# A two-layer attention and feed-forward kernel: attention steps group by group, squares taken from the PSUM bank, two normalisations on VectorE

## The chip, the cores and the metric

The kernel runs on the 8 cores of one Trainium2 chip. Each core takes 4 of the 32 batches and needs nothing from the others. The metric is the device time in microseconds of the slowest core, from one launch of the program; lower is better.

## What is computed

Four residual updates of x (32 batches, 64 positions, 512 channels), with a context of the same shape. Cut to what matters:

```python
x = x + _L0_xattn_ref(_layernorm(x), ctx, ctx, Wq, Wk, Wv, Wo, bo, g)   # linear attention, 8 heads of 64
x = x + _L0_ffn_ref(_layernorm(x), A, B, Wr, br)                        # 8 weighted low-rank experts, rank 16
x = x + _L1_xattn_ref(_layernorm(x), ctx, Wq, Wk, Wv, Wo, q_norm_w, k_norm_w)
x = x + _L1_ffn_ref(_layernorm(x), w_q, scales)                         # quantised 512 x 512 weights

# the end of _L0_xattn_ref: projected output, then a norm over its 64 channels
out = einsum('bcn,oc->bon', out, Wo) + bo[None, :, None]
norm = maximum(sqrt(sum(out * out, axis=1, keepdims=True)), 1e-12)
return out / norm * g * sqrt(64)

# _L1_xattn_ref: keys and values come from context and latents together
kv = concatenate([context, latents], axis=1)
q, k, v = latents @ Wq, kv @ Wk, kv @ Wv          # 32 query heads, 8 key heads of 128, 4 to a group
q, k = rms_norm(q, q_norm_w), rms_norm(k, k_norm_w)
out = softmax(q @ k.T / sqrt(128)) @ v
return out @ Wo
```

All values are float32.

## The kernel before

A core's 4 batches are two pairs, p=0 and p=1, of 128 rows each (two batches of 64 positions). Everything runs by pair: `xres[:, p, :]` holds the pair's residual stream.

**The small layers** (0 to about 105 us). For each pair: project queries and keys, exponents, transposes, a context product, `mix`, and `output`, which leaves the projected result in the PSUM bank `op0`. From there a chain of single steps leads to the second latent of the pair. In the order in which they hang on each other: `store_output` (ScalarE, bank to `obuf` with the bias), `square` (ScalarE, from `obuf`), `sum_squares` (TensorE), `bound_sum` (VectorE), `inverse_norm` (GpSimd), `widen` (ScalarE), `widen_norm` (TensorE), `first_residual` (VectorE, ends with the moments of y), `y_root` (GpSimd, four small operations of `inverse_root`), `normalise_y` (ScalarE), `transpose_y`, `copy_y`, `router_and_low`, `router_logits`, `router_exp`, `scale_low`, `transpose_low`, `copy_low`, `ffn_output`, `second_residual` (VectorE, ends with the moments of z), `z_root` (GpSimd), `normalise_z` (ScalarE), `transpose_z` (TensorE), `z_high` (ScalarE) and `z_low` (VectorE). The last two write z as a high and a low part into `latent_t`; only then can attention use the pair.

Beside this, the keys and values of the context are made for all 8 groups of heads (`context_project`, `context_evacuate`, `context_root`, `context_values`, `context_scale`, `context_keys`); they do not depend on x.

**The attention** (to about 262 us). 16 steps: 8 groups times 2 pairs. The table `AT_STEP` says which group and pair step i is; before, it starts (0,0), (1,0), (0,1), (1,1) and goes group by group from group 2 on. Step i is `keys_values` and `queries` (TensorE, each as three products of high and low parts), `evacuate` and `square_queries` (ScalarE), `key_root` and `query_root` (GpSimd), `scale_keys` and `scale_queries` (VectorE), `transpose_keys`, `transpose_queries`, their copies, `scores`, `max_scores`, `exp_scores`, `normalise_probs` (GpSimd), `transpose_probs`, `attend` and `output_project`, which `add_output` adds to `xres`.

The weights of a group come by DMA in two halves; `kq_high` (ScalarE) and `kq_low` (GpSimd) make the high and low part of each of four pieces of 768 columns, `wo_high` (ScalarE) and `wo_low` (VectorE) the same for the output weights. `keys_values` of a group's first step waits for two low pieces, `queries` for all four. SyncE's queue sends the first output weights and group 1 only after the moments of y of both pairs (`ystats_ready`), since they land in `obuf`.

**The last feed-forward** (from about 260 us) dequantises its weights, multiplies and stores.

**What sets the order.** Nothing is scheduled at run time: each engine runs through its own table, `PE_ORDER`, `ACT_ORDER`, `POOL_ORDER` and `DVE_ORDER`, strictly in sequence. A step is a function with its semaphore waits at its head; an engine that waits holds everything behind it. Names in the rows: `normalised` is the tile of `normalise_y` and `normalise_z`, `wide` that of the copied transpose, `l_wkq` and `l_wo` the split weights, `raw_kq`, `raw_wo` and `obuf` where they land, `qs` the scaled queries, `q_r` their root, `zr` and `zmom` the root and moments of z.

## Time and profile before

| | us |
|---|---|
| median of 3 runs | 278.85 |
| lowest and highest | 278.21, 293.36 |
| the profiled execution's own time | 277.42 |
| its span on the slowest core (core 7) | 275.1 |
| spans of the 8 cores | 273.8 to 275.1 |
| mean granted TensorE clock, core 0 and core 7 | 0.994 and 0.981 |

The profiled execution is one run of the program. Its span goes from the first to the last instruction of a core; 2.3 us of its time lie outside. All times in the rows count from the start of the span on core 7. PE is TensorE, DVE VectorE, ACT ScalarE, POOL GpSimd, SP SyncE. An engine's idle time is a loss only where the end of the program waits for it.

### The profile page before, as it was taken

The page shows a single profiled execution, that of the slowest core. Times are in us where ns is not written, and L with a number is a line of the kernel's source. Part 1 is how long each engine was busy: PE and PEld are TensorE (multiplying, and loading weights), DVE is VectorE, ACT ScalarE, POOL GpSimd, SP SyncE. Part 2 cuts the span into 40 slices and gives each one's busy share as a digit, 9 for nine tenths or more (in the row PEclk, how much of TensorE's full clock was granted, in tenths as well). Part 3 has the DMA queues.
Part 4 walks back from the last instruction along what each step waited for, and adds up shares of the span by engine and source line. Part 5 has one row for each costly group of instructions (what it writes and reads, how often), then busy time and mean ns, then how long its engine had stood idle before and what let it go on. Part 6 is the DMA issues. An engine that isn't in the chain of part 4 may idle for free.

```text
span 275.1 us, 5113 instructions; the slowest of 8 cores (273.8 to 275.1 us)
## 1 busy us (share of the span) xinstructions
PE 258.0 (94%) x1716; PEld 213.1 (77%) x1716; DVE 171.1 (62%) x327; ACT 187.8 (68%) x503; POOL 159.5 (58%) x186
## 2 busy tenths in 40 slices
PE   5799999999999758879999999999999999999895
PEld 5467674689859547769888898898988889888773
DVE  0599898687345254654484577755775485878663
ACT  2378889797975567738793887967676777687320
POOL 1106376586967459529879758689564961331650
PEclk9999999999999995979999999999999999999999
DMA  4999700000000850640473328533174103722002
GB/s 105 287 286 318 268 2 1 2 0 2 2 1 1 223 160 13 216 147 7 131 246 123 114 79 235 183 115 121 43 227 163 68 5 106 272 76 76 1 2 77
DMA packets 9530, 31.03 MB, mean 113 GB/s; under 512 B 1568, under 2 KB 1824, under 8 KB 9504
## 3 DMA queue, kind: packets, MB, share of 16 engines
q1 hardware_dynamic: 9216, 30.17, 35.2%
q10 hardware_dynamic: 288, 0.52, 0.7%
q8 instruction: 14, 0.23, 0.3%
q14 instruction: 12, 0.10, 0.1%
HBM read 30.17 MB, written 0.52 MB: 112 GB/s over the span
## 4 chain that ended last, share of the span: by engine, by line
PE 84%; DVE 4%; DMA 3%; POOL 3%; issue 2%; ACT 2%; SPq 0%; POOLq 0%; DVEq 0%
PE op L1376 6%; PE op L1378 6%; PE op L1377 6%; PE kp L634 5%; PE tqp L1376 5%; PE tqp L1378 5%; PE tqp L1377 5%; PE kp L620 3%; PE kp L406 3%; PE gmp L441 3%; DMA qT<-in_l_wo 3%; PE op L475 3%; PE op L564 3%; PE qp L395 2%; PE qp L1376 2%; PE gmp L1376 2%
## 5 line engine op out<-in xcount | busy, mean ns | idle before, releaser
L1038 POOL TENSOR_TENSOR l_wkq<-raw_kq,l_wkq 128x768 fp32r<-128x768 f32 x32 | 59.0, 1863 | 10.0 <-ACT l_wkq L885 10.0
L1376 PE MATMUL op<-l_wkq,latent_t 128*128 128x512 f32 x64 | 26.6, 415 | 2.5 <-DVE qs L1276 2.1
L885 ACT ACTIVATE l_wkq<-raw_kq 128x768 fp32r<-128x768 f32 x32 | 25.7, 849 | 2.5 <-DMA raw_kq<-in_l_w 2.5
L1063 POOL TENSOR_TENSOR p_norm<-p_exp,prec 128x512 f32<-128x512 f32 x16 | 16.6, 1040 | 18.1 <-DVE prec L1291 14.6
L1376 PE MATMUL tqp<-l_wo,oT 128*128 128x512 f32 x64 | 26.2, 410 | 0.1
L1378 PE MATMUL op<-l_wkq,latent_t 128*128 128x512 f32 x64 | 25.7, 401 | 0.0
L1377 PE MATMUL op<-l_wkq,latent_t 128*128 128x512 f32 x64 | 25.6, 400 | 0.0
L1378 PE MATMUL tqp<-l_wo,oT 128*128 128x512 f32 x64 | 25.2, 393 | 0.0
L1377 PE MATMUL tqp<-l_wo,oT 128*128 128x512 f32 x64 | 25.0, 391 | 0.0
L940 ACT ACTIVATE p_exp<-kp,bias 128x128 f32<-128x128 f32 x64 | 22.7, 376 | 2.6 <-DVE bias L1284 2.6
L998 POOL TENSOR_TENSOR qn<-qn,qrec 128x1024 f32<-128x1024 f32 x8 | 15.1, 1902 | 10.0 <-DVE qrec L1144 9.9
L1376 PE MATMUL gmp<-l_wkq,latent_t 128*128 128x256 f32 x64 | 19.2, 300 | 0.0
L1377 PE MATMUL gmp<-l_wkq,latent_t 128*128 128x256 f32 x64 | 18.0, 281 | 0.0
L1378 PE MATMUL gmp<-l_wkq,latent_t 128*128 128x256 f32 x64 | 17.9, 280 | 0.0
L1045 POOL TENSOR_TENSOR q_r<-q_ms,consts 128x4 f32<-128x4 f32 x16 | 16.8, 1049 | 1.3
L1269 DVE TENSOR_REDUCE q_ss<-q_sq 128x4 f32<-128x512 f32 x16 | 10.9, 681 | 10.5 <-ACT q_sq L913 10.5
L1276 DVE TENSOR_TENSOR qs<-op,q_r 128x512 f32<-128x512 f32 x16 | 11.0, 689 | 9.8 <-POOL q_r L1045 9.7
L1284 DVE TENSOR_REDUCE bias<-kp 128x4 f32<-128x512 f32 x16 | 11.0, 685 | 9.0 <-PE kp L634 8.9
L913 ACT ACTIVATE q_sq<-op 128x512 f32<-128x512 f32 x16 | 9.6, 598 | 9.7 <-PE op L1378 9.6
L1376 PEld LDWEIGHTS op<-l_wkq,latent_t 128*128 128x128 f32 x64 | 12.2, 190 | 5.1 <-issue 2.9
L1296 DVE TENSOR_TENSOR pT<-qp,pT 128x512 fp32r<-128x512 f32 x16 | 11.0, 687 | 6.1 <-ACT pT L948 6.0
L1378 PEld LDWEIGHTS op<-l_wkq,latent_t 128*128 128x128 f32 x64 | 12.3, 192 | 2.9
(257 smaller groups left out, 794.9 us busy)
## 6 DMA issues: line engine op xcount, KB each, us to landing
raw_kq<-in_l_w SPq DMA_DIRECT2D x16, 768.0 KB, 5.6
raw_kv<-in_l_w SPq DMA_DIRECT2D x8, 512.0 KB, 13.6
obuf<-in_l_w SPq DMA_DIRECT2D x8, 512.0 KB, 4.3
raw_wo<-in_l_w SPq DMA_DIRECT2D x8, 512.0 KB, 4.2
...
```

Source lines behind the costliest of these rows:

```text
L634: mm = nc.tensor.matmul(sp_[:, at:at + P], qT[:, b, half * P:(half + 1) * P], keys(i, b), start=True, stop=True)
L885: nc.scalar.activation(kq(group, 0, q * KQ_PIECE, KQ_PIECE), raw_piece(raw_kq, q, KQ_PIECE), ACT.Copy).then_inc(S["kq_high"], 1)
L940: last = nc.scalar.activation(pe_[:, a, :], sp_[:, a * P:(a + 1) * P], ACT.Exp, bias=bias[:, a:a + 1], accum_out=psum_[:, a:a + 1])
L998: nc.gpsimd.tensor_tensor(heads(qn[:, :, j, :]), heads(qn[:, :, j, :]), spread(qrec[:, p, :, j, :], L0_DH), ALU.mult).then_inc(S["q_norm"], 1)
L1038: nc.gpsimd.tensor_tensor(kq(group, 1, q * KQ_PIECE, KQ_PIECE), raw_piece(raw_kq, q, KQ_PIECE), plain(kq(group, 0, q * KQ_PIECE, KQ_PIECE) ...
L1045: return nc.gpsimd.tensor_tensor(root[:], mean[:], consts[:, 0:n], ALU.pow)
L1063: nc.gpsimd.tensor_tensor(pn[:], pe_[:], spread(prec[:], P), ALU.mult).then_inc(S["p_normed"], 1)
L1276: nc.vector.tensor_tensor(qs[:].rearrange("p (h d) -> p h d", h=GROUP), qp.rearrange("p (h d) -> p h d", h=GROUP), spread(q_r[:], P), ALU. ...
L1284: nc.vector.tensor_reduce(bias[:], sp_.rearrange("p (a k) -> p a k", a=4), AX.X, ALU.max, negate=True).then_inc(S["bias_ready"], 1)
L1376: nc.tensor.matmul(out, stationary[0], moving[0], start=first, stop=False)
L1377: nc.tensor.matmul(out, stationary[0], moving[1], start=False, stop=False)
L1378: return nc.tensor.matmul(out, stationary[1], moving[0], start=False, stop=last)
```

## The change

Four things change together.

1. `AT_STEP` becomes group by group from the first step: (0,0), (0,1), (1,0), (1,1), and so on.
2. `square` reads the bank `op0` with the bias itself and no longer waits for `store_output`, which now comes after it. `first_residual` gets a wait for the store.
3. `normalise_y` and `normalise_z` move from ScalarE to VectorE, as (x - mean) x root with one instruction each. `y_root` and `z_root` on GpSimd need two operations instead of four. The waits that protect the moments now name `yn_ready` and `zn_ready`.
4. All four order tables are written anew.

```diff
-AT_STEP = [(0, 0), (1, 0), (0, 1), (1, 1)] + [(g_, p_) for g_ in range(2, L1_KV) for p_ in range(HP)]
+AT_STEP = [(g_, p_) for g_ in range(L1_KV) for p_ in range(HP)]
...
+def inverse_deviation(nc, chain, mom, r, consts):
+
+    chain.link(nc.gpsimd.tensor_tensor(r[:, 0:1], mom[:, 1:2], consts[:, LN_COL:LN_COL + 1], ALU.add))
+    return nc.gpsimd.tensor_tensor(r[:, 1:2], r[:, 0:1], consts[:, 0:1], ALU.pow)
...
             def store_output(p):
 
+                act.wait_ge(S["sq_done"], p + 1)
+                nc.scalar.activation(pair_of(obuf, p), op0, ACT.Identity, bias=bo[:]).then_inc(S["o_stored"], 1)
+
+            def square(p):
+
                 if p == 0:
                     act.wait_ge(S["f_in"], 80)
                 act.wait_ge(S["o_done"], p + 1)
-                nc.scalar.activation(pair_of(obuf, p), op0, ACT.Identity, bias=bo[:]).then_inc(S["o_stored"], 1)
-
-            def square(p):
-
-                act.wait_ge(S["o_stored"], p + 1)
                 at_least(act, S["ss_done"], p)
-                nc.scalar.activation(sq[:], pair_of(obuf, p), ACT.Square).then_inc(S["sq_done"], 1)
+                nc.scalar.activation(sq[:], op0, ACT.Square, bias=bo[:]).then_inc(S["sq_done"], 1)
...
-            def normalise_z(p):
-
-                act.wait_ge(S["zr_ready"], p + 1)
-                act.wait_ge(S["yt_done"], p + 1)
-                nc.scalar.activation(zn[:], pair_of(xres, p), ACT.Identity, bias=zr[:, 2:3],
-                                     scale=zr[:, 1:2]).then_inc(S["zn_ready"], 1)
...
-                inverse_root(nc, chain, zmom, zr, consts).then_inc(S["zr_ready"], 1)
+                inverse_deviation(nc, chain, zmom, zr, consts).then_inc(S["zr_ready"], 1)
...
+                dve.wait_ge(S["o_stored"], p + 1)
                 dve.wait_ge(S["rp_done"], p + 1)
...
+            def normalise_z(p):
+
+                dve.wait_ge(S["zr_ready"], p + 1)
+                dve.wait_ge(S["yt_done"], p + 1)
+                nc.vector.tensor_scalar(zn[:], pair_of(xres, p), zmom[:, 0:1], zr[:, 1:2], ALU.subtract,
+                                        ALU.mult).then_inc(S["zn_ready"], 1)
...
-                at_least(dve, S["zr_ready"], p)
+                at_least(dve, S["zn_ready"], p)
```

`normalise_y` and `y_root` change as `normalise_z` and `z_root` do.

The orders at the turn from the small layers to attention. On TensorE before, from the last `context_project` on (`qs` transposed is step 0's queries, `normalised` is z of p=1, `l1_wkq1` are group 1's weights):

```order
L1378 MATMUL qp<-kv_high1,kv_low1 128x256
L620 MATMUL kp<-ident,qs 128x128 x4
L537 MATMUL qp<-ident,context_ks0 128x128 x2
L530 MATMUL tqp<-ident,normalised 128x128 x4
L611 MATMUL tkp<-ident,ks0 128x128
L537 MATMUL qp<-ident,context_ks1 128x128 x2
L634 MATMUL kp<-kT_first,l1_qT 128x128 x4
L1376 MATMUL gmp<-l1_wkq1,latent_t 128x256
```

and after, in the same place (L537 is now `transpose_z`, L627 `transpose_queries`, L544 `context_keys`); the first piece ends with step 0's `keys_values`, the second starts with its last product:

```order
L1387 MATMUL qp<-kv_high1,kv_low1 128x256
L537 MATMUL tqp<-ident,normalised 128x128 x4
L1385 MATMUL gmp<-l1_wkq0,latent_t 128x256
...
L1387 MATMUL gmp<-l1_wkq0,latent_t 128x256
L544 MATMUL qp<-ident,context_ks0 128x128 x2
L627 MATMUL kp<-ident,qs 128x128 x4
L1385 MATMUL op<-l1_wkq0,latent_t 128x512
...
L618 MATMUL tkp<-ident,ks0 128x128
L641 MATMUL kp<-kT_first,l1_qT 128x128 x4
L544 MATMUL qp<-ident,context_ks1 128x128 x2
L1385 MATMUL gmp<-l1_wkq1,latent_t 128x256
```

The transpose of z comes ahead of step 0's `keys_values` and of the transposed queries, and a second full step of group 0 stands before the first product with group 1's weights.

On ScalarE before, from the evacuation of the last context group on (`normalised` is `normalise_z` of p=1, `latent_t` its `z_high`):

```order
L870 ACTIVATE context_ks,context_ss<-qp 128x128 x2
L874 ACTIVATE v_last<-qp 64x2x128 x2
L885 ACTIVATE l_wkq<-raw_kq 128x768 x2
L895 ACTIVATE l_wo<-obuf 128x512
L885 ACTIVATE l_wkq<-raw_kq 128x768 x2
L843 ACTIVATE normalised<-xres,zr 128x512
L929 ACTIVATE l_qT<-kp 128x4x2x64
L921 ACTIVATE kT_first<-tkp,qk 128x2x64
L895 ACTIVATE l_wo<-obuf 128x512
L895 ACTIVATE l_wo<-raw_wo 128x512
L857 ACTIVATE kT_last<-qp,qk 128x4x64 x2
L940 ACTIVATE p_exp,psums<-kp,bias 128x128 x4
```

and after, from the same evacuation:

```order
L863 ACTIVATE context_ks,context_ss<-qp 128x128 x2
L867 ACTIVATE v_last<-qp 64x2x128 x2
L842 ACTIVATE latent_t<-tqp 128x4x128
L878 ACTIVATE l_wkq<-raw_kq 128x768
L896 ACTIVATE k_sq,k_ss<-gmp 128x128
L898 ACTIVATE v_first<-gmp 64x128 x2
L878 ACTIVATE l_wkq<-raw_kq 128x768 x2
```

`z_high` now follows the evacuation directly; the weight pieces come behind it.

On VectorE after, from the second residual of p=1 on (`normalised` is the moved `normalise_z`, `latent_t` is `z_low`, `qs` is `scale_queries` of step 0):

```order
L1212 TENSOR_TENSOR xres<-tqp,xres 128x512
L1213 BN_STATS zstats<-xres 128x6
L1215 MEMSET spare 128x1
L1216 BN_AGGR zmom<-zstats 128x2
L1277 TENSOR_REDUCE q_ss<-q_sq 128x4
L1236 TENSOR_TENSOR v_last<-qp,v_last 64x2x128 x2
L1189 TENSOR_SCALAR normalised<-xres,zmom,zr 128x512
L1246 TENSOR_TENSOR context_ks<-qp,context_r 128x256
L1236 TENSOR_TENSOR v_last<-qp,v_last 64x2x128 x2
L1221 TENSOR_TENSOR latent_t<-tqp,latent_t 128x4x128
L1246 TENSOR_TENSOR context_ks<-qp,context_r 128x256
L1284 TENSOR_TENSOR qs<-op,q_r 128x512
```

Before, `z_low` of p=1 stood behind the scaled queries, the scores' maximum and the reciprocal of step 0.

## Rows read from the trace of the kernel before

**Rows 1.** The page: busy time of each engine; the granted clock in 40 slices.

```profile
PE 258.0 (94%) x1716; PEld 213.1 (77%) x1716; DVE 171.1 (62%) x327; ACT 187.8 (68%) x503; POOL 159.5 (58%) x186
...
PEclk9999999999999995979999999999999999999999
```

**Rows 2.** Windows: length, then busy us of each engine (instructions), granted clock, DMA share.

```profile
14.00:84.00 70.00, 70.00 (x576) 50.59 (x575) 52.07 (x84) 57.90 (x127) 42.05 (x38) 1.00 0.26 86
...
84.00:98.00 14.00, 12.36 (x84) 10.49 (x84) 5.29 (x14) 7.75 (x25) 6.87 (x9) 1.00 0.55 144
98.00:112.00 14.00, 9.24 (x53) 8.03 (x52) 6.01 (x16) 9.96 (x27) 11.94 (x17) 0.76 0.30 96
112.00:126.00 14.00, 11.88 (x67) 10.30 (x66) 8.47 (x17) 7.38 (x19) 5.35 (x10) 0.88 0.45 137
...
154.00:250.00 96.00, 96.00 (x593) 85.02 (x592) 64.27 (x126) 72.61 (x216) 59.26 (x65) 1.00 0.40 126
```

**Rows 3.** Timeline, TensorE, 87 to 120 us, where it waited: start, duration, [idle before].

```profile
91.24 0.66 PE L503 MATMUL tqp<-ident,normalised 128*128 128x128 f32 x4 [0.59 <-ACT normalised L817]
...
92.58 1.19 PE L512 MATMUL tqp<-ffn_in,wide 128*128 128x136 f32 x8 [0.69 <-ACT wide L824]
...
95.93 1.12 PE L524 MATMUL tqp<-ffn_out,lowT 128*128 128x512 f32 x2 [0.37 <-ACT lowT L836]
...
104.17 1.09 PE L620 MATMUL kp<-ident,qs 128*128 128x128 f32 x4 [4.28 <-DVE qs L1276]
...
111.45 0.47 PE L1376 MATMUL op<-l_wkq,latent_t 128*128 128x512 f32 x1 [0.40 <-POOL l_wkq L1038]
...
118.52 0.47 PE L1376 MATMUL op<-l_wkq,latent_t 128*128 128x512 f32 x1 [2.12 <-DVE qs L1276]
```

**Rows 4.** Timeline, VectorE: first and second residual of p=1 and their moments.

```profile
86.48 0.75 DVE L1176 SCALAR_TENSOR_TENSOR obuf<-obuf,g,tqp 128x512 f32<-128x512 f32 x1 [2.82 <-PE tqp L495]
...
88.72 0.18 DVE L1182 BATCH_NORM_AGGREGATE ymom<-ystats 128x2 f32<-128x6 f32 x1
...
97.10 0.69 DVE L1204 TENSOR_TENSOR xres<-tqp,xres 128x512 f32<-128x512 f32 x1 [1.91 <-PE tqp L524]
...
98.56 0.18 DVE L1208 BATCH_NORM_AGGREGATE zmom<-zstats 128x2 f32<-128x6 f32 x1
```

**Rows 5.** Timeline, GpSimd: root of z of p=1, then group 1's weight pieces.

```profile
98.82 0.19 POOL L220 TENSOR_TENSOR zr<-zmom,consts 128x1 f32<-128x1 f32 x1 [6.19 <-DVE zmom L1208]
99.09 0.56 POOL L221 TENSOR_TENSOR zr<-zr,consts 128x1 f32<-128x1 f32 x1
...
99.99 0.19 POOL L223 TENSOR_TENSOR zr<-zr,consts 128x1 f32<-128x1 f32 x1
...
104.06 7.24 POOL L1038 TENSOR_TENSOR l_wkq<-raw_kq,l_wkq 128x768 fp32r<-128x768 f32 x4
```

**Rows 6.** Timeline, ScalarE: store, square, `normalise_z` and `z_high` of p=1.

```profile
80.26 0.67 ACT L797 ACTIVATE obuf<-op,l_bo 128x512 f32<-128x512 f32 x1
80.96 0.63 ACT L803 ACTIVATE sq<-obuf 128x512 f32<-128x512 f32 x1
...
104.70 0.80 ACT L843 ACTIVATE normalised<-xres,zr 128x512 f32<-128x512 f32 x1
...
111.58 0.61 ACT L849 ACTIVATE latent_t<-tqp 128x512 fp32r<-128x512 f32 x1
```

**Rows 7.** Line L1100, layer 0's normalisation on VectorE: durations in ns, min/median/max.

```profile
L1100 DVE TENSOR_SCALAR xn<-xres,moments,rstd x2: 536/536/537, 10.8 to 33.2; 128x512 f32<-128x512 f32 x2
```

**Rows 8.** DMA issues of the page: KB each, median us to landing.

```profile
raw_kq<-in_l_w SPq DMA_DIRECT2D x16, 768.0 KB, 5.6
```

**Rows 9.** Timeline, VectorE and GpSimd near 207 us: a weight piece on each.

```profile
206.50 1.83 POOL L1038 TENSOR_TENSOR l_wkq<-raw_kq,l_wkq 128x768 fp32r<-128x768 f32 x1 [0.18 <-ACT l_wkq L885]
208.18 1.30 DVE L1244 TENSOR_TENSOR l_wo<-obuf,l_wo 128x512 fp32r<-128x512 f32 x2 [1.77 <-ACT l_wo L895]
```

More of the change, by code:

```diff
@@ new lines @@
+    context_project:4.0 context_project:4.1 transpose_y:0 context:1.2 context:1.3 transpose_q:1.2.0 context_keys:3
+    router_and_low:0 transpose_q:1.2.1 transpose_q:1.3.0 mix:1 transpose_low:0 transpose_q:1.3.1 ffn_output:0
+    output:1 transpose_z:0 sum_squares:1 context_project:5.0 context_project:5.1 widen_norm:1 context_keys:4
+    context_project:6.0 context_project:6.1 transpose_y:1 router_and_low:1 queries:0 transpose_low:1 context_keys:5
+    ffn_output:1 context_project:7.0 context_project:7.1 transpose_z:1 keys_values:0 context_keys:6
@@ new lines @@
+    transpose_queries:0 queries:1 keys_values:1 transpose_keys:0 scores:0 context_keys:7 keys_values:2
+    transpose_keys:1 transpose_queries:1 queries:2 transpose_keys:2 scores:1 transpose_probs:0 keys_values:3
+    queries:3 transpose_queries:2 attend:0 scores:2 transpose_probs:1 output_project:0 keys_values:4 queries:4
+    transpose_keys:3 transpose_queries:3 keys_values:5 transpose_keys:4 scores:3 attend:1 transpose_probs:2
+    transpose_queries:4 queries:5 output_project:1 attend:2 keys_values:6 transpose_keys:5 scores:4 queries:6
@@ new lines @@
+    transpose_probs:3 transpose_queries:5 keys_values:7 output_project:2 queries:7 scores:5 attend:3
+    transpose_keys:6 transpose_queries:6 transpose_probs:4 keys_values:8 output_project:3 attend:4 scores:6
+    transpose_queries:7 queries:8 keys_values:9 transpose_keys:7 output_project:4 transpose_probs:5 queries:9
+    scores:7 transpose_keys:8 attend:5 keys_values:10 transpose_probs:6 transpose_queries:8 output_project:5
+    queries:10 keys_values:11 scores:8 transpose_keys:9 transpose_queries:9 transpose_probs:7 attend:6 queries:11
@@ new lines @@
+    transpose_keys:10 output_project:6 keys_values:12 transpose_queries:10 scores:9 attend:7 queries:12
+    transpose_queries:11 scores:10 transpose_keys:11 transpose_probs:8 output_project:7 transpose_keys:12
+    transpose_probs:9 attend:8 keys_values:13 transpose_queries:12 scores:11 queries:13 output_project:8 attend:9
+    transpose_probs:10 transpose_keys:13 keys_values:14 scores:12 output_project:9 attend:10 keys_values:15
+    transpose_keys:14 transpose_probs:11 queries:14 transpose_queries:13 transpose_probs:12 attend:11 scores:13
@@ L96 @@
-    exp_k:1.3.0 exp_k:1.3.1 copy_k:1.1.0 copy_k:1.1.1 context_evacuate:2 copy_q:1.0.0 copy_q:1.0.1 exp_q:1.2
-    weights:4 widen:0 copy_k:1.2.0 context_keys:2 copy_k:1.2.1 kq_high:0.2 copy_q:1.1.0 context_evacuate:3
-    exp_q:1.3 copy_q:1.1.1 normalise_y:0 copy_k:1.3.0 copy_k:1.3.1 copy_y:0 weights:5 kq_high:0.3 context_keys:3
-    copy_g:1 router_exp:0 copy_q:1.2.0 copy_q:1.2.1 copy_low:0 copy_q:1.3.0 copy_q:1.3.1 context_evacuate:4
-    weights:6 normalise_z:0 store_output:1 square:1 z_high:0 context_keys:4 widen:1 context_evacuate:5 weights:7
@@ new lines @@
+    second_residual:0 normalise_z:0 bound_sum:1 context_values:4 z_low:0 context_scale:4 first_residual:1
+    normalise_y:1 context_values:5 router_logits:1 scale_low:1 context_scale:5 second_residual:1 sum_queries:0
+    context_values:6 normalise_z:1 context_scale:6 context_values:7 z_low:1 context_scale:7 scale_queries:0
+    values_low:0 scale_keys:0 sum_queries:1 values_low:1 scale_keys:1 wo_low:0.0 scale_queries:1 max_scores:0
+    wo_low:0.1 values_low:2 wo_low:0.2 scale_keys:2 reciprocal_probs:0 sum_queries:2 max_scores:1 wo_low:0.3
@@ L1010, in y_root @@
                 at_least(pool, S["yn_ready"], p)
[L1011 removed]
+                inverse_deviation(nc, chain, ymom, yr, consts).then_inc(S["yr_ready"], 1)
             def z_root(p):
```

231 lines of the change are left out of this document (106 added, 125 removed).

## The prediction

> **What bounds the kernel now.** I read the page first, then the busy time of each engine by stretch, then the instructions of each engine in order of time where TensorE stops. The page says that TensorE is busy 94% of the span, that no other engine passes 68% (its own weight loads lie beside its matmuls), and that the granted clock is below full in a stretch around the middle [rows 1]. So the end is set by TensorE's work plus TensorE's pauses, and an edit on another engine counts only where TensorE waits for it. The stretches show where that is [rows 2]: from 14 to 84 us TensorE is busy 70.00 of 70.00 us, and from 154 to 250 us 96.00 of 96.00. Between them, from 84 to 126 us, it is busy 12.36 + 9.24 + 11.88 = 33.48 of 42 us: 8.52 us idle. There the clock is also down: granted 0.76 over 14 us and 0.88 over 14 us, so at its lower level (1.2 instead of 2.4 GHz) it loses 0.24 x 14 + 0.12 x 14 = 5.04 us; some of that falls into idle time, I count 4.7. The hole costs 8.5 + 4.7 = 13.2 us. That is the most that this change can give back here; the tail after 250 us is left out, its steps stand almost as they did.
>
> The hole is the turn from the small layers to attention. TensorE's waits in it name the chain [rows 3]: 0.59 for ScalarE's `normalise_y`, 0.69 for its copy of the transposed y, 0.37 for `copy_low`, 4.28 for VectorE's scaled queries, 0.40 for a weight half from GpSimd, 2.12 for the scaled queries of step 1. The lines under them show why the second latent pair (p=1) is so late. Its second residual is ready at 98.6 [rows 4], GpSimd's four small operations for the root end at 100.2 [rows 5], yet ScalarE normalises z at 104.70, behind four pieces of weights in its order, and copies the transposed z only at 111.58 [rows 6]. Attention hides this by taking group 1 of pair 0 as step 1; but that step needs group 1's weights, whose four low parts fill GpSimd from 104.06 to 111.30 [rows 5].
>
> **The change part by part.** I count from T, the end of the second `output` (p=1); in the trace T is about 80.0, since `store_output` waits for it and starts at 80.26 behind another operation [rows 6]. What TensorE does before T is the same set of steps in both kernels.
>
> Before T. TensorE had no idle time from 14 us on, so shorter chains for pair 0 gain nothing there. The new order could add waits. I followed the first 40 steps with the rows' durations: it waits about half a microsecond more near 15 us and stands 0.3 to 0.6 ahead by 45 us. I take +0.2 us of gain, bounds -1.5 to +1.
>
> Squares from the bank: before, the store (0.67) and then the square (0.63) stood between `output` and the sum of squares [rows 6]. Now only the square does: 0.7 less on the chain. The store follows, and the new wait of `first_residual` on it ends at T + 1.4, over 3 us before it is needed. The bank comes free 0.05 earlier or later; whoever waits for it has 0.5 us in hand.
>
> Normalisations on VectorE: GpSimd drops two of four operations, from 99.65 to 100.18, 0.53 us [rows 5]. The normalisation itself took 0.80 on ScalarE [rows 6]; the same form on VectorE, that of layer 0, took 0.536 [rows 7]. So 0.53 + 0.26 = 0.8 us less on each of the chain's two links. VectorE gets 4 x 0.54 = 2.1 us more work, in a stretch where it is busy less than half of the time [rows 2]. ScalarE's order is relieved of a waiting instruction, which matters more: in the trace its queue held z back by 4.5 us.
>
> The new order at the turn, worked out step by step with the rows' durations. Sum of squares at T + 0.7 (behind a transpose of 0.44: 0.3 wait). First residual from T + 5.0, and with 2.4 us from its start to its moments [rows 4] done at T + 7.4. Root 0.8, normalisation 0.5: transposed y can start at T + 8.9, and TensorE has run out at T + 8.1: 0.8 wait. The copy of it costs 0.7 as before. Then `queries` of step 0 (2.8 us) hides exponent and scaled low part. `ffn_output` still waits 0.3 and ends at T + 15.9. Second residual 1.6, root 0.85; but VectorE's order puts a query sum (0.69) and context values (0.86) ahead of `normalise_z`, so it ends at T + 19.6, with TensorE done at T + 18.6: 1.0 wait. `transpose_queries` of step 0 stands behind the low part of z and a context scale on VectorE, ready at T + 22.8, with TensorE free at 21.7: 1.1 wait. Scores of step 0 wait for `copy_keys`, behind an evacuation on ScalarE: 1.3. Then the last weight piece of group 1, and step 1's scores and step 0's probabilities: 0.3 + 0.4 + 0.3 = 1.0. Sum of the new waits: 0.3 + 0.8 + 0.7 + 0.3 + 1.0 + 1.1 + 1.3 + 1.0 = 6.5 us.
>
> The longest single wait is then 1.3 us instead of 4.28. In the trace the clock fell during the 4.28 and once more after the 2.12; I take it that it stays up. Its bounds: nothing lost, or the whole 4.7 again.
>
> The loads of weights: SyncE's queue keeps its order, but its start hangs on the second residual's moments, at T + 7.4 instead of T + 8.9. A load of 768 KB takes 5.6 us in the median [rows 8]; group 1 lands before ScalarE can take it at T + 20. No cost.
>
> A neighbour's lock: `wo_low` reads two SBUF operands. In the trace one starts at 208.18 after VectorE had stood 1.77 us, while GpSimd ran a weight piece from 206.50 to 208.33 [rows 9]. The profile blames ScalarE; the ends fit GpSimd better. The new order has `wo_low` beside `kq_low` in the first attention steps, so I add 0.7 us (bounds 0 to 1.8).
> By the Trainium skill (SBUF — State Buffer, the section on its two separate sides), a VectorE operation with two SBUF inputs and a GpSimd operation that reads SBUF exclude each other for a whole instruction; the row agrees with 1.77 us. The sum stands without the page; what the rule would do in the steady stretch is the third rival.
>
> Sum: 13.2 - 6.5 - 0.7 + 0.2 = 6.2 us saved. The profiled execution took 277.42 us (span 275.1 and 2.3 around it), 1.4 below the median of 278.85. 277.42 - 6.2 = 271.2; with the same distance, 272.6 for the median.
>
> **The rivals.** 1. The turn closes better than I worked out: orders on five engines interlock, and the waits of 1.0, 1.1, 1.3 and 1.0 may shrink to half. Then 2.2 + 0.7 + 0.6 more come back, 9.7 in all: 269.1. For it: the same kind of order leaves 0.00 idle in two long stretches [rows 2]. Against it: y's chain is a chain of single instructions and no order shortens it.
> 2. The gain is mostly eaten. Pair 1 must now be ready at once for step 1, which before had no need of it. Five waits within 18 us may let the clock fall again, 7 us at half clock costing 3.4, and 1.0 more of waiting: 6.2 - 4.4 = 1.8 saved, 277.0. For it: the second fall of the clock came after waits of only 0.40 and 2.12 [rows 3]. Against it: TensorE works most of the time between mine.
> 3. Slower: in groups 2 to 7 the lock bites. There are 24 pieces each of `wo_low` and `kq_low`, and TensorE has no spare time there. If 8 of them hold VectorE 1.77 us with TensorE waiting behind, that is 14.2 us: 272.6 + 14.2 = 286.8. It decides from four pieces on (3.5 x 1.77 = 6.2). For it: [rows 9]. Against it: in the old order such holds cost TensorE nothing from 154 to 250, with VectorE busy 64 of 96 us [rows 2].
> 4. The change does not do what it says: pair 1 still comes late because `normalise_z` waits on VectorE as it did on ScalarE. Its place in the order, three instructions behind the moments, speaks against it; it would give rival 2's time.
>
> **How the numbers follow.** Forecast 0.50, rival 1 0.15, rivals 2 and 4 0.27, rival 3 0.08. A measurement of this kernel tells about 2% from no change, 5.6 us, that is below 273.3. The forecast's own range is 270.0 to 275.0 (waits and clock 2.5 us either way), some three quarters of it faster by over 2%; with rival 1 that is 0.38 + 0.15 = 0.53. Within 2%: the rest of the forecast, rivals 2 and 4, and a little of 3: 0.38. Slower by over 2%: 0.09, rival 3 and what the steady stretch may hold besides. The range takes in rival 1 and rival 2 with something below and above: 267.5 to 279.0.
>
> **What would show it.** Right: TensorE idle from 84 to 126 us falls from 8.5 to near 7 with nothing above 1.5 us, granted clock 1.00 there, z normalised within 2.5 us of its moments, 154 to 250 still full. Wrong: a wait over 2 us at `queries` or `keys_values` of step 1 or 2 (late z, late weights), a clock below 0.9 in the turn, idle time of TensorE before 84 or after 126 us, or VectorE standing over 1 us at `wo_low` with TensorE waiting behind it.

## The result and the profile after

The changed kernel takes 0.9874 times the time of the one before, 95% interval 0.9829 to 0.992: 3.5 us of 277.4 saved (2.2 to 4.7 by the interval). The profiled execution took 275.91 us (span 273.6, core 7) against 277.42. Three of its five runs fell in a slower state of the chip (292 to 295 us), so its plain median, 292.42, says nothing of the change, and all ratios here are of fast runs to fast runs. Measured again on another chip beside the experiments: 0.9896 (0.9861 to 0.993).

So it is faster, inside the range, by 3.5 us: a little over half of the 6.2 us forecast. The 2% mark was not reached, where I had put 0.53.

The page after. TensorE is busy 94% as in [rows 1]; the dip of the clock in the middle is gone, and a new one stands near the end:

```profile
PE 256.5 (94%) x1716; PEld 211.8 (77%) x1716; DVE 176.7 (65%) x331; ACT 185.0 (68%) x499; POOL 163.1 (60%) x178
...
PEclk9999999999999999999999999999999999999799
```

The windows of core 7, same columns as [rows 2]:

```profile
14.00:84.00 70.00, 68.46 (x562) 48.86 (x563) 52.72 (x84) 57.78 (x128) 40.60 (x33) 1.00 0.26 87
84.00:98.00 14.00, 12.40 (x83) 10.34 (x83) 6.63 (x17) 6.71 (x21) 7.59 (x7) 1.00 0.45 141
98.00:112.00 14.00, 11.04 (x79) 9.88 (x79) 8.93 (x22) 9.64 (x25) 11.43 (x17) 1.00 0.28 102
112.00:126.00 14.00, 13.02 (x83) 11.08 (x82) 9.00 (x18) 11.74 (x39) 12.38 (x12) 1.00 0.52 160
126.00:154.00 28.00, 27.79 (x176) 24.60 (x175) 18.77 (x36) 22.80 (x69) 21.90 (x24) 1.00 0.49 157
154.00:250.00 96.00, 95.92 (x591) 84.97 (x590) 63.76 (x120) 67.14 (x199) 58.90 (x63) 1.00 0.39 116
250.00:265.00 15.00, 13.12 (x62) 10.44 (x61) 9.79 (x18) 6.25 (x19) 7.57 (x9) 0.89 0.12 37
```

From 84 to 126 us TensorE is busy 12.40 + 11.04 + 13.02 = 36.46 of 42 us at full clock: 5.54 idle instead of 8.52. But between 14 and 84 us, where it had no idle time, it now has 1.54. Part of that is a later start of this core (see below); the comparison step by step gives 0.8.

Its waits in the turn, the answer to [rows 3] (0.20 us at `sum_squares`, at 82.69, stands ahead of them):

```profile
87.90 0.39 PE L1385 MATMUL qp<-kv_high,kv_low 128*128 128x256 f32 x1 [0.56 <-ACT kT_last L850]
91.19 0.66 PE L510 MATMUL tqp<-ident,normalised 128*128 128x128 f32 x4 [0.20 <-DVE normalised L1182]
92.53 1.19 PE L519 MATMUL tqp<-ffn_in,wide 128*128 128x136 f32 x8 [0.69 <-ACT wide L824]
101.77 0.66 PE L537 MATMUL tqp<-ident,normalised 128*128 128x128 f32 x4 [0.79 <-DVE normalised L1189]
105.00 0.63 PE L627 MATMUL kp<-ident,qs 128*128 128x128 f32 x4 [0.95 <-DVE qs L1284]
111.17 1.13 PE L641 MATMUL kp<-kT_first,l_qT 128*128 128x128 f32 x8 [1.23 <-issue]
118.06 0.30 PE L618 MATMUL tkp<-ident,ks 128*128 128x128 f32 x1 [0.68 <-ACT kT_first L914]
...
121.50 0.47 PE L1385 MATMUL op<-l_wkq,latent_t 128*128 128x512 f32 x1 [0.23 <-DVE qs L1284]
```

And the chain of pair 1 in the timeline, the answer to [rows 4 to 6]: from its moments to z normalised it takes 99.81 to 101.72, 1.9 us, where it had been 98.74 to 105.50. VectorE stands at `normalise_z` only behind a query sum and the context values, as the order says:

```profile
99.63 0.18 DVE L1216 BATCH_NORM_AGGREGATE zmom<-zstats 128x2 f32<-128x6 f32 x1
...
99.89 0.19 POOL L222 TENSOR_TENSOR zr<-zmom,consts 128x1 f32<-128x1 f32 x1 [3.99 <-DVE zmom L1216]
100.15 0.56 POOL L223 TENSOR_TENSOR zr<-zr,consts 128x1 f32<-128x1 f32 x1
...
100.41 0.86 DVE L1236 TENSOR_TENSOR v_last<-qp,v_last 64x256 fp32r<-64x256 f32 x2
...
100.95 0.81 POOL L1019 TENSOR_TENSOR context_r<-context_ms,consts 128x2 f32<-128x2 f32 x1
...
101.19 0.53 DVE L1189 TENSOR_SCALAR normalised<-xres,zmom,zr 128x512 f32<-128x512 f32 x1
```

**A ledger by stage.** To see where time went on all eight cores I cut each core's span at the first matmul of the same steps. In both kernels TensorE does the same steps between two such cuts, in another order. Medians of 8 cores in us, of the profiled execution:

| stage, from the first matmul of ... | before | after | difference |
|---|---|---|---|
| (start) to `project_q:0.0` | 11.50 | 11.51 | 0 |
| `project_q:0.0` to `project_k:1.0` (the opening) | 21.94 | 22.98 | +1.04 |
| `project_k:1.0` to `output:1` | 42.85 | 42.62 | -0.23 |
| `output:1` to `output_project:13` (turn, steady stretch) | 175.18 | 169.48 | -5.70 |
| `output_project:13` to `:14` | 5.22 | 5.19 | -0.03 |
| `output_project:14` to `:15` (the tail) | 5.12 | 6.45 | +1.33 |
| `output_project:15` to the end | 13.22 | 13.23 | +0.01 |
| sum | 275.03 | 271.46 | -3.57 |

The medians of these stages repeat between chips to 0.1 us (the start does not), so they show what the whole time hides: the turn gave back 5.7 us, and 2.4 were spent again, in the opening and the tail. The slowest core of this execution has more against it: core 7 reaches `project_q:0.0` at 12.69, not 11.52, since its first loads landed late (cores of either kernel lie between 10.2 and 12.7 there), and its clock fell near 255 us. The medians of the whole spans, 274.65 and 271.48, differ by 3.2.

**The tail.** In both traces VectorE makes four weights of the last feed-forward (`f1_weight`, two SBUF operands, one instruction each). Before, they stood apart; now all four stand ahead of `probs_low:15`, for which `output_project:15`'s chain waits. The timeline of core 0 after:

```profile
251.00 1.89 DVE L1343 SCALAR_TENSOR_TENSOR raw_kq<-raw_kq 128x512 f32<-128x512 int32 x3
...
252.43 3.30 POOL L1066 TENSOR_TENSOR l_wkq<-raw_kq,l_wkq 128x512 fp32r<-128x512 f32 x2 [2.19 <-ACT l_wkq L956]
...
252.80 1.79 DVE L1343 SCALAR_TENSOR_TENSOR obuf<-obuf 128x512 f32<-128x512 int32 x1
...
254.52 0.68 DVE L1304 TENSOR_TENSOR pT<-qp,pT 128x512 fp32r<-128x512 f32 x1
...
256.89 0.69 DVE L1312 TENSOR_TENSOR oT<-qp,oT 128x512 fp32r<-128x512 f32 x1 [1.10 <-ACT oT L948]
```

Three take 1.89 together, the fourth alone 1.79, on seven cores of eight; on core 7, where GpSimd's pair starts 0.16 us behind it and not ahead of it, 0.68. A second effect shows on core 7: SyncE's queue, whose order has not changed, issues six loads for the last feed-forward up to 238.1 and the last half of `raw_wo` right behind them at 239.8; before, 7 us lay between (234.1 and 241.1). That half lands after 9.6 us instead of 4, and ScalarE stands for it, with the exponents of step 15 behind:

```profile
249.38 1.15 ACT L888 ACTIVATE l_wo<-raw_wo 128x512 fp32r<-128x512 f32 x2 [1.93 <-DMA raw_wo<-in_l_w]
...
253.31 0.66 PE L653 MATMUL qp<-ident,p_norm 128*128 128x128 f32 x4 [1.84 <-POOL p_norm L1056]
```

On core 0 TensorE waits there 0.57 us only. On core 7 the clock fell right behind the 1.84: that is the 0.89 of the last window.

### The profile page after: what moved, and what is told of

Its sections match the earlier page's. It is cut to its first block and busy times, and to the rows that moved or that the text cites. A ratio compares the mean times of both kernels' runs of the same rounds, so it can differ in the third digit from the quotient of the medians.

```text
span 273.6 us, 5106 instructions; the slowest of 8 cores (270.6 to 273.6 us)
## 1 busy us (share of the span) xinstructions
PE 256.5 (94%) x1716; PEld 211.8 (77%) x1716; DVE 176.7 (65%) x331; ACT 185.0 (68%) x499; POOL 163.1 (60%) x178
## 5 line engine op out<-in xcount | busy, mean ns | idle before, releaser
L1031 POOL TENSOR_TENSOR l_wkq<-raw_kq,l_wkq 128x768 fp32r<-128x768 f32 x32 | 60.8, 1911 | 4.1 <-ACT l_wkq L878 4.1
L1056 POOL TENSOR_TENSOR p_norm<-p_exp,prec 128x512 f32<-128x512 f32 x16 | 17.4, 1090 | 20.2 <-DVE prec L1299 14.5
L1385 PE MATMUL tqp<-l_wo,oT 128*128 128x512 f32 x64 | 26.6, 416 | 0.1
L878 ACT ACTIVATE l_wkq<-raw_kq 128x768 fp32r<-128x768 f32 x32 | 26.3, 847 | 0.2
L1385 PE MATMUL op<-l_wkq,latent_t 128*128 128x512 f32 x64 | 26.1, 408 | 0.2 <-DVE qs L1284 0.2
L1387 PE MATMUL tqp<-l_wo,oT 128*128 128x512 f32 x64 | 25.8, 403 | 0.0
L1386 PE MATMUL tqp<-l_wo,oT 128*128 128x512 f32 x64 | 25.8, 403 | 0.0
L1386 PE MATMUL op<-l_wkq,latent_t 128*128 128x512 f32 x64 | 25.2, 393 | 0.0
L1387 PE MATMUL op<-l_wkq,latent_t 128*128 128x512 f32 x64 | 25.2, 393 | 0.0
L1385 PE MATMUL gmp<-l_wkq,latent_t 128*128 128x256 f32 x64 | 18.5, 289 | 0.2 <-DVE ks L1271 0.2
L906 ACT ACTIVATE q_sq<-op 128x512 f32<-128x512 f32 x16 | 9.6, 603 | 12.7 <-PE op L1387 12.7
L1386 PE MATMUL gmp<-l_wkq,latent_t 128*128 128x256 f32 x64 | 17.9, 280 | 0.0
L1387 PE MATMUL gmp<-l_wkq,latent_t 128*128 128x256 f32 x64 | 17.9, 280 | 0.0
L948 ACT ACTIVATE oT<-qp 128x512 fp32r<-128x512 f32 x16 | 9.6, 600 | 10.7 <-PE qp L1387 10.6
L1319 DVE TENSOR_TENSOR xres<-tqp,xres 128x512 f32<-128x512 f32 x16 | 11.0, 685 | 7.8 <-PE tqp L1387 7.8
L1025 POOL TENSOR_TENSOR kv_low<-raw_kv,kv_high 128x1024 fp32r<-128x1024 f32 x6 | 14.1, 2372 | 3.0 <-ACT kv_high L797 3.0
L1387 PEld LDWEIGHTS tqp<-l_wo,oT 128*128 128x128 f32 x64 | 12.4, 194 | 2.8
```

Of the source, the lines that this page charges most:

```text
L878: nc.scalar.activation(kq(group, 0, q * KQ_PIECE, KQ_PIECE), raw_piece(raw_kq, q, KQ_PIECE), ACT.Copy).then_inc(S["kq_high"], 1)
L1025: nc.gpsimd.tensor_tensor(split_kv(group, 1)[:], raw_kv[group][:], plain(split_kv(group, 0)[:]), ALU.subtract).then_inc(S["ckv_low"], 1)
L1031: nc.gpsimd.tensor_tensor(kq(group, 1, q * KQ_PIECE, KQ_PIECE), raw_piece(raw_kq, q, KQ_PIECE), plain(kq(group, 0, q * KQ_PIECE, KQ_PIECE) ...
L1056: nc.gpsimd.tensor_tensor(pn[:], pe_[:], spread(prec[:], P), ALU.mult).then_inc(S["p_normed"], 1)
L1319: nc.vector.tensor_tensor(at, yp, at, ALU.add).then_inc(S["y_added"], 1)
L1385: nc.tensor.matmul(out, stationary[0], moving[0], start=first, stop=False)
```

## The experiments

All ratios are to the kernel before, on the same chip. The changed kernel itself stood in as a control (e0). "Opening", "middle", "turn" and "tail" are the stages of the ledger: from `project_q:0.0`, from `project_k:1.0`, from `output:1`, and the last two up to `output_project:15`.

**e0_changed.** No edit.

> The changed kernel once more, unaltered, to stand beside the others on the same chip. By the stages of the first trace (from the first project_q to the first project_k of pair 1 23.0 us, on to the second output 42.6, on to step 13's output_project 169.5, to step 14's 5.2, to step 15's 6.45) each stage repeats within 0.1 us; only the start, which hangs on the first loads, and a clock fall move a core. Ratio to the kernel before 0.987 to 0.992.

Measured 0.9896 (0.9861 to 0.993); opening 22.95, middle 42.62, turn 169.54, tail 5.19 and 6.45. On cores 3 and 5 the clock fell at 12.7 to 12.9 us for 6.8 us and the opening took 25.3; they were the slowest (274.5 and 274.1, the others 270.3 to 271.8). The windows of core 3 (last but two: the granted clock):

```profile
12.00:14.00 2.00, 1.41 (x4) 0.33 (x4) 1.54 (x3) 1.04 (x4) 0.00 (x0) 0.73 1.06 339
14.00:16.00 2.00, 1.95 (x6) 1.22 (x8) 1.97 (x2) 0.67 (x2) 0.00 (x0) 0.50 0.93 305
```

### Is the turn's gain made by the orders or by the code?

**e6_code_alone.** The new code with the old `AT_STEP` and the four old orders; in them `square` stands ahead of `store_output`, and the normalisations are in VectorE's table (a line of ScalarE's shown).

```diff
-AT_STEP = [(g_, p_) for g_ in range(L1_KV) for p_ in range(HP)]
+AT_STEP = [(0, 0), (1, 0), (0, 1), (1, 1)] + [(g_, p_) for g_ in range(2, L1_KV) for p_ in range(HP)]
...
+    square:1 store_output:1 z_high:0 context_keys:4 widen:1 context_evacuate:5 weights:7 evacuate:0 copy_y:1
```

> The kernel before with the squares from the bank and the normalisations on VectorE, but with its own AT_STEP and its own orders (the moved steps put in at the same links of the chain). If the gain of the change lies in the new orders and in the step table: at most 1 us faster than before, with a wait of TensorE near 4 us still there and the clock still falling. If it lies in the shorter chain: 3 us or more faster, since 2.3 us go from the chain and the clock then stays up.

Measured 1.0099 (1.006 to 1.0139): 1% slower than before, where I had expected at most 1 us of gain. In its trace the turn takes 174.3 us on cores 0 and 1 and 174.7 to 178.9 on the others. The 4.0 us wait for `qs` is still there, as it should be. New is a wait of 1.90 at `transpose_y:1`, 0.59 in [rows 3]. Timeline of core 0:

```profile
89.53 2.35 POOL L1024 TENSOR_TENSOR kv_low<-raw_kv,kv_high 128x1024 fp32r<-128x1024 f32 x1
89.60 2.57 DVE L1181 TENSOR_SCALAR normalised<-xres,ymom,yr 128x512 f32<-128x512 f32 x1 [0.94 <-POOL yr L222]
...
92.22 0.66 PE L509 MATMUL tqp<-ident,normalised 128*128 128x128 f32 x4 [1.90 <-DVE normalised L1181]
```

The moved instruction, priced at 0.54 [rows 7], took 2.57: GpSimd had begun a weight piece 0.07 us ahead of it. On five cores the clock fell at or within 3 us of this wait's end; core 2:

```profile
93.00:97.00 4.00, 3.20 (x18) 2.96 (x19) 1.84 (x8) 1.24 (x4) 0.00 (x0) 0.78 1.01 314
```

**e8_free_y.** The same, with one step moved, to test that reading.

```diff
-context_keys:4 widen:1 context_evacuate:5 weights:7 evacuate:0 copy_y:1
+context_keys:4 widen:1 context_evacuate:5 evacuate:0 copy_y:1 weights:7
```

> The kernel with the orders and the context steps of before but the squares and normalisations of the change; against it only ScalarE's step weights:7 moves behind copy_y:1, so that GpSimd's weights:7 (TENSOR_TENSOR of two SBUF inputs, 2.35 us) cannot start while VectorE normalises y:1. In that kernel core 0 shows TensorE waiting 1.9 us for normalised of y:1, whose TENSOR_SCALAR on VectorE took 2.57 us beside weights:7. Theory A, VectorE and GpSimd shut each other out of the port: the instruction now takes about 0.5 us and the wait of transpose_y:1 falls from 1.9 to 0.5 us or less; the stage from output:1 to output_project:13 loses up to 1.5 us on cores without a fall of the clock. Rival B, the 2.57 us are something else (semaphores, a cold start of the operation, a transfer): duration and wait stay within 0.3 us. Rival C: A is right but the time comes back as the wait for qs in context_project:7.1 (1.6 us now, would be 3): the stage stays at 174.3.

Measured 0.9941 (0.9915 to 0.9968), 1.6% below e6. The instruction takes its 0.55 us and TensorE's wait is gone from the rows:

```profile
90.22 0.55 DVE L1181 TENSOR_SCALAR normalised<-xres,ymom,yr 128x512 f32<-128x512 f32 x1 [0.94 <-POOL yr L222]
```

No clock falls there any more, and the turn takes 172.3 to 172.7 on five cores. Theory A held, B and C fell. So the two code edits alone, with this collision out of the way, give 0.6% and 2.5 us of the turn's 5.7 (medians 175.18 and 172.66). The wait for `qs` is still 3.97 us there and the clock still falls around it; with the new orders and the new `AT_STEP` both are gone, which makes the rest. These two were never run apart. Nor was the kernel before with this one step moved alone, so that a part of the 0.6% could be the moved step's.

The length of these falls also says something of their price. In this run cores 0, 4 and 6 had one fall of 3.4 us (turn 172.3), cores 1 and 3 one of 6.8 (172.66), cores 2, 5 and 7 one of 6.8 and a second of 3.4 (174.1 to 174.2). The longer first fall costs 0.4 us, where half of the 3.4 us more at the lower clock would be 1.7; the second fall costs 1.5. The trace of before has the same three sorts of cores (173.35, 173.8, 175.2), and shows why: on core 0, where the first fall was short, TensorE waits 1.50 us for group 1's weight piece, on core 3, where it was long, 0.19. What the slow clock costs there is taken out of the next wait. (e8 has the same pair: 1.61 on core 0, 0.69 on core 2.)

```profile
111.95 0.47 PE L1376 MATMUL op<-l_wkq,latent_t 128*128 128x512 f32 x1 [1.50 <-POOL l_wkq L1038]
...
111.75 0.47 PE L1376 MATMUL op<-l_wkq,latent_t 128*128 128x512 f32 x1 [0.19 <-POOL l_wkq L1038]
```

**e3_normalise_act.** The changed kernel with both normalisations back on ScalarE, at the place of the chain, and GpSimd's four operations.

```diff
-                inverse_deviation(nc, chain, zmom, zr, consts).then_inc(S["zr_ready"], 1)
+                inverse_root(nc, chain, zmom, zr, consts).then_inc(S["zr_ready"], 1)
...
-    context_evacuate:4 square:1
+    context_evacuate:4 normalise_z:0 square:1
...
-    context_keys:5 context_evacuate:7 z_high:1
+    context_keys:5 normalise_z:1 context_evacuate:7 z_high:1
```

> The changed kernel, with normalise_y and normalise_z back on ScalarE (four root operations on GpSimd again), at the same places of the chain, in the new orders. If the move to VectorE shortens each link by 0.8 us, as the sum had it: transpose_y of pair 1 waits about 1.0 us instead of 0.20 and transpose_z of pair 1 0.8 more than 0.82 or less, since it no longer stands behind VectorE's context values; 1.0 to 1.6 us slower. If only the orders count: within 0.3 us of the changed kernel.

Measured 1.0026 (1.0009 to 1.0044): the whole gain is gone, more than the 1.0 to 1.6 us that I had expected. The stage to `output:1` grows by 0.45 and the turn by 2.0 us. For pair 1 the waits for the two normalised tiles are 1.00 and 1.20 instead of 0.20 and 0.82, and the next one for `qs` 1.53 instead of 0.91: 0.8, 0.4 and 0.6, or 1.8 for two links that I had priced at 0.8 each. The rest is pair 0, whose links I had counted at nothing: TensorE waits 0.23 us for its normalised y and 0.44 for its z, where it had not waited. On core 6 and core 3 the clock fell at 92 to 95 us as well.

So the parts do not add up one by one: the code without the orders (e8) gives 0.6%, the orders without the moved normalisations nothing, both together 1.0 to 1.3%.

**e5_square_obuf.** The squares from `obuf` again, behind the store.

```diff
-                nc.scalar.activation(sq[:], op0, ACT.Square, bias=bo[:]).then_inc(S["sq_done"], 1)
+                nc.scalar.activation(sq[:], pair_of(obuf, p), ACT.Square).then_inc(S["sq_done"], 1)
```

> The changed kernel, with the square again behind the store and from obuf. If the 0.7 us on the chain counts in full: 0.7 us slower from the second output to step 13. If TensorE's order hides it (it has two context products of 1.4 us ahead of the widened norm, and the trace shows only 0.43 us at widen_norm with no wait): 0 to 0.3.

Measured 0.9937 (0.9897 to 0.9977). `sum_squares:1` waits 0.86 instead of 0.20 and the turn is 0.6 longer, as priced:

```profile
82.59 1.05 PE L494 MATMUL tqp<-same_batch,sq 128*128 128x2 f32 x8 [0.86 <-ACT sq L810]
```

But on cores 1, 3 and 7 the clock fell at 83.1 to 83.9 us, behind this very wait, and their turn took 171.65. Core 1:

```profile
84.00:88.00 4.00, 4.00 (x25) 3.98 (x24) 1.12 (x3) 0.63 (x1) 2.82 (x2) 0.63 0.00 0
```

A wait that is 0.66 longer costs 0.6 on five cores and 2.1 on three.

**e7_turn.** The longest wait left, 1.23 at `scores:0`: the transposed keys of step 0 earlier.

```diff
-    transpose_queries:0 queries:1 keys_values:1 transpose_keys:0 scores:0
+    transpose_queries:0 queries:1 transpose_keys:0 keys_values:1 scores:0
```

> The changed kernel, with TensorE's transpose of step 0's keys moved ahead of step 1's keys_values and ScalarE's copy of it ahead of step 1's evacuation. If the wait of 1.23 us at step 0's scores is a matter of these two places alone: it goes, and the stage from the second output to step 13 is 0.9 to 1.2 us shorter. If the roots and weight pieces on GpSimd bound this place anyway: the wait turns up again at queries of step 2 and the stage gains 0.3 us or less.

Measured 0.9903 (0.9867 to 0.9939), no different from the control. On cores 2 to 5, whose granted clock was 0.994 to 1.000 (0.895 to 0.897 on the others), the wait is 0.21, but new ones of 0.52 for `ks` and 0.26 for a weight piece stand behind it, and the turn takes 169.2 to 169.4: 0.1 to 0.3 gained of 1.0. Weights and VectorE's queue are due at nearly the same time.

### Where were the 2.4 us spent?

**e1_f1_late.** VectorE's four `f1_weight` steps apart.

```diff
-    add_output:12 attended_low:13 max_scores:15 wo_low:7.1 probs_low:14 wo_low:7.2
-    wo_low:7.3 reciprocal_probs:15 add_output:13 attended_low:14 f1_weight:0 f1_weight:1 f1_weight:2 f1_weight:3
-    probs_low:15 add_output:14 attended_low:15
+    add_output:12 f1_weight:0 attended_low:13 max_scores:15 wo_low:7.1 probs_low:14
+    wo_low:7.2 wo_low:7.3 reciprocal_probs:15 add_output:13 f1_weight:1 attended_low:14 probs_low:15 f1_weight:2
+    add_output:14 f1_weight:3 attended_low:15
```

> The changed kernel, with VectorE's four f1_weight steps spread out: two ahead of the last attended_low steps, two behind probs_low of step 15. Theory A (the tail is longer because VectorE makes the four last-layer weights, 2.4 to 3.6 us, ahead of the low part of step 15's probabilities): from the start of step 14's output_project to that of step 15's 5.1 to 5.3 us instead of 6.45 on a core at full clock, 1.2 us off the whole. Rival B (the last half of the output weights lands too late, ScalarE holds step 15's exponents behind it): nothing gained there, and core to core the tail still differs by the landing time. Rival C (the clock falls by itself in the tail): no gain on the cores that were at full clock.

`output_project:14` to `:15` takes 5.11, 1.34 less; the stage ahead of it 5.51 instead of 5.19, since `f1_weight:1` holds the low part of step 14. Net 1.0: median span 270.2. The time, 0.9903 (0.987 to 0.9935), does not tell it from the control.

**e2_load_first.** The last `raw_wo` loads ahead of the six others.

```diff
                         load_o(sp, S, raw_wo, w_d, group - 1, h)
-                        if group == L1_KV and h == 0:
-                            sp.wait_ge(S["kq_low"], PIECES * L1_KV)
-                            for c in range(HC - 1):
-                                load_f1(c)
+            sp.wait_ge(S["kq_low"], PIECES * L1_KV)
+            for c in range(HC - 1):
+                load_f1(c)
```

> The changed kernel, with SyncE's queue issuing the last half of the output weights ahead of the six loads of the last layer instead of behind them. Theory B: it lands about 4.5 us after its issue instead of 9.6, ScalarE's wait of 1.93 us ahead of step 15's exponents goes, TensorE's wait for p_norm of 1.8 us shrinks to about 1, and cores 2 and 7 keep full clock in the tail: the slowest core gains 1 to 2.5 us, the fast cores 0.3 or nothing. Theory A alone: no core changes by more than 0.3 us.

The load lands in 4.2 us, `output_project:13` to `:14` takes 5.19 on every core, and `:14` to `:15` stays at 6.45. So the queue's order made the 0.8 us between steps 13 and 14 that only core 7 had (and core 6 in e0), not the 1.33 of all cores. Time 0.9918 (0.9891 to 0.9946).

**e9_lock.** What makes the fourth `f1_weight` slow? `f1_high:0`, `:1` (ScalarE) behind `attended_high:15`, so that GpSimd has nothing to do then.

```diff
-    probs_high:15 f1_high:0 f1_high:1 attended_high:15 f1_high:2
+    probs_high:15 attended_high:15 f1_high:0 f1_high:1 f1_high:2
...
-    attend:15 column_sums:0 column_sums:1 transpose_u:0 output_project:15 column_sums:2
+    attend:15 transpose_u:0 output_project:15 column_sums:0 column_sums:1 column_sums:2
```

> The changed kernel with ScalarE's f1_high:0 and f1_high:1 behind attended_high:15, and TensorE's column_sums:0 and :1 behind output_project:15, so that GpSimd's f1_low:0 (two TENSOR_TENSOR of 3.3 us together) no longer runs while VectorE makes f1_weight:0 to 3. Theory A (lock): the fourth TENSOR_SCALAR of L1343, which takes 1.79 us on 7 of 8 cores, takes 0.7 us on all of them. Rival B (something of VectorE's own): it stays at 1.8 us. By A probs_low:15 comes 1.1 us earlier, and the stage from output_project:14 to :15 falls from 6.45 to about 5.4 us; the last stages may get longer by as much as f1_low is late (up to 2 us).

The four steps take 0.68 each on all eight cores, and `:14` to `:15` 5.34:

```profile
250.63 1.88 DVE L1343 SCALAR_TENSOR_TENSOR raw_kq<-raw_kq 128x512 f32<-128x512 int32 x3
...
252.44 0.68 DVE L1343 SCALAR_TENSOR_TENSOR obuf<-obuf 128x512 f32<-128x512 int32 x1
...
255.41 0.69 DVE L1312 TENSOR_TENSOR oT<-qp,oT 128x512 fp32r<-128x512 f32 x1 [0.86 <-ACT oT L948]
...
256.16 0.50 PE L1385 MATMUL tqp<-l_wo,oT 128*128 128x512 f32 x1 [0.83 <-DVE oT L1312]
```

The edit also takes two column sums, 0.94 us of TensorE's work, out of this stage. They are not what shortens it: in both traces `output_project:15` starts 0.06 us behind the end of VectorE's `attended_low:15` (L1312, 257.58 and 256.10), and in e9 TensorE waits 0.83 in their place. So 1.1 of the tail's 1.33 is GpSimd in VectorE's way. From `output_project:15` to the last feed-forward it then takes 5.83 instead of 4.23: 0.94 of that is the moved column sums, and 0.48 a wait for the late `f1_low`. The kernel ran once, so there is no ratio.

**e4_old_opening.** The four orders of before up to `context_keys:1` and its neighbours, then the new ones.

```diff
-    project_k:0.0 value_output project_q:0.0 transpose_k:0.0.0 project_k:0.1 project_q:0.1 context_project:0.0
+    project_k:0.0 value_output project_q:0.0 transpose_k:0.0.0 transpose_k:0.0.1 project_k:0.1 project_q:0.1
```

> The changed kernel, with the opening (the first 35 us) of all four orders taken from the kernel before; the same steps are done where the two are joined. If the new opening costs what the traces say: from the first project_q to the first project_k of pair 1 21.9 us instead of 23.0, about 0.8 to 1.0 us faster in all. If TensorE catches up later by itself, as it did in my working: no gain.

Measured 0.993 (0.9907 to 0.9953). The opening is back at 21.94, yet the middle takes 44.52, 1.9 more: TensorE now waits 0.79 at `context_keys` at 40 us, 0.19 further on, and 0.47 instead of 0.31 at `output:0`. I read it as work of the other engines that the old opening leaves for later and the new middle counts on; that is not shown. On balance the kernel is some 0.9 us slower than the changed one by the ledger, where I had expected it 0.8 to 1.0 faster, or no different. What the new opening costs shows on core 0 in three waits where the old one had one of 0.50:

```profile
12.41 0.66 PE L434 MATMUL tkp<-ident,kexp 128*128 128x128 f32 x4 [0.39 <-ACT kexp L775]
...
14.63 1.13 PE L402 MATMUL qp<-l_wq,xn 64*128 64x512 f32 x4 [0.43 <-DVE qn L1125]
...
22.35 0.44 PE L544 MATMUL op<-ident,context_ks 128*128 128x128 f32 x2 [0.43 <-DVE context_ks L1246]
```

**e10_best.** The repairs of e1 (with `f1_weight:1` behind `attended_low:14`), e2 and e7 together.

> The changed kernel with three repairs: raw_wo's last loads issued ahead of the six f1 loads; VectorE's four f1_weight steps spread out (:0 ahead of attended_low:13, :1 behind attended_low:14, :2 behind probs_low:15, :3 behind add_output:14) instead of all four ahead of probs_low:15; transpose_keys:0 ahead of keys_values:1. Theory A (the tail's 1.33 us are these steps, loads and steps add up): op13 to op14 5.19 us on every core, op14 to op15 5.1 to 5.3 instead of 6.45, span's median 270.0, and a ratio 0.004 to 0.007 below that of the changed kernel. Rival B: what is repaired in one place waits in the next (f1 needed by column_sums, ending later): the stages from output_project:15 to the end grow by as much, median 271.3.

Measured 0.9864 (0.9815 to 0.9912). Turn 169.2, tail 5.19 and 5.20, the end unchanged (13.23), median span 269.9: 1.5 below the control's 271.35, and theory A's 270.0 to 0.1. Its ratio is the lowest of the study, 0.003 below the control's where A had 0.004 to 0.007, and its interval still overlaps the control's.

## Why the prediction came out as it did

**The hole and its waits: right in sum, less in terms.** From T on, 6.0 us were forecast (6.2 less the 0.2 before T), and the stage measured 5.70. That the sum came so near is in part luck, since three of its terms missed and two of the misses cancel the third. The waits came where they were placed and nearly as large: 0.20 at `sum_squares` (forecast 0.3), 0.20 at the transposed y (0.8), 0.69 at its copy (0.7), 0.82 or 0.79 at the transposed z (1.0), 0.95 or 0.91 at the queries (1.1), 1.23 at the scores (1.3), 0.68 and 0.22 behind them (1.0), and 0.56 for a context product that I had not listed: 5.5 us in all, for 6.5. Idle time from 84 to 126 us fell from 8.52 to 5.54, by 3.0 (forecast 2.0); 4.7 more was to come from the clock. The clock did stay up on every core, but what is left for it is 5.7 - 3.0 = 2.7, or 3.0 with the 0.3 us of new idle between 126 and 250. This is a difference and no run measures it alone, but e8 and the cores of before point the same way: a longer fall next to a wait cost 0.4 where the sum of low clock over time said 1.7. The step that failed is "granted 0.76 over 14 us" turned straight into us, less a guess of 0.3 for idle time: 4.7 forecast, about 3.0 come back. Smaller waits (5.5 for 6.5) and a steady stretch that lost 0.3 instead of the lock's 0.7 made up for it.

**The lock: its evidence was misread.** I had put VectorE's 1.77 us in [rows 9] down to GpSimd. It was ScalarE, as the profile said:

```profile
207.51 1.15 ACT L895 ACTIVATE l_wo<-obuf 128x512 fp32r<-128x512 f32 x2 [0.84 <-PE tqp L1378]
```

The first of these two high parts ends at 208.15, and `wo_low` starts at 208.18, while GpSimd's piece still runs to 208.33. All 32 `wo_low` of that core take 0.68 to 0.77 us in the trace before, so it shows no lock on them, and what the prediction says of this row does not hold. In the changed kernel the lock is there: on every core five of the 32 take 1.1 to 1.4 us, 2.7 us more in all, each begun while a GpSimd instruction of 512 or 768 columns ran. Yet TensorE loses only 0.3 us from 126 to 250. The term of 0.7 had no row behind it, and most of it did not come.

**Before T: wrong sign.** "+0.2 us of gain" was -0.8 (+1.04 in the opening, -0.23 after it), inside the bounds of -1.5 to +1. Core 0 waits 0.39, 0.43 and 0.43 us (the last near 22 us) where the old order had one wait of 0.50. I had expected the new order to have made that up by 45 us and to stand 0.3 to 0.6 ahead; it makes up 0.23.

Of the signs of being wrong, one came: idle time of TensorE before 84 us (1.54) and after 126 (0.3 up to 250).

**The tail: left out, and wrong.** "The tail after 250 us is left out, its steps stand almost as they did" cost 1.33 us on every core and 1.0 more on one. Four short VectorE steps had moved together, in front of one that TensorE waits for: that stood in the new order, and I had not read it there. With -0.8 and -1.33 instead of +0.2 and 0, the forecast would have been 3.9 saved; measured 3.5.

**The moved normalisations: right for pair 1, left out for pair 0.** e3 gives 1.8 us for pair 1's two links, against 1.6, and 2.4 us in all. "Shorter chains for pair 0 gain nothing there" held for the old orders, in which TensorE had no idle time; in the new ones pair 0's links make the other 0.6.

**The squares: right.** 0.7 priced, 0.66 measured in e5. What rides on it, the clock on three cores, was not seen.

**The rivals.** Rival 1 did not come: its four waits, of 1.0, 1.1, 1.3 and 1.0, stand at 0.8, 0.9, 1.23 and 0.9, not at half. Rival 2's fall of the clock did not come either; after nine waits of 0.20 to 1.23 no core's clock fell in the turn, in this run or in the control. Rival 4 is out: z is normalised 1.9 us after its moments. Rival 3's lock is real, but its place was wrong. In the steady stretch TensorE hardly notices it (95.92 of 96 us). It costs where VectorE is on the chain: 1.1 us at `f1_weight` (e9), and 2.0 us at `normalise_y` in e6 (e8 took it away and with it 1.6% of the time), where the changed kernel's order happens to have GpSimd at small operations. That the instruction which the change moves to VectorE can be held up had no term in my sum.

The rows show 2.57 against 0.55 us for an instruction with one SBUF input and 1.79 against 0.68 for one with two, both while GpSimd read SBUF. The Trainium skill (SBUF — State Buffer, section "Who interferes with whom") names both sorts: VectorE contends with a GpSimd instruction that reads SBUF when it has two SBUF inputs itself, and also for a `tensor_scalar` that runs in a two-port mode, whoever starts first holding the pair for the whole instruction. By that rule, both traces agree, also in which of the two engines started first (89.53 before 89.60, 252.43 before 252.80); that this `tensor_scalar` runs in a two-port mode is inferred from the hold-up, no row gives its mode. A row of the changed kernel does not fit "for the whole instruction": GpSimd's instruction on two columns ran from 100.95 for 0.81 us, and the `tensor_scalar` that began inside it at 101.19 took its 0.53. The profile's spans on GpSimd are rough, but the GpSimd instructions that held VectorE up in these rows were all long ones, of 512 columns or more, so the rule is taken here for those alone. I had weighed only the rule's first half.
